# A two-layer graph network: the first node pass is left out and the first edge stage normalises the rows that it gathers

**Profile.** The page is one execution under the profiler, slowest core; times in us unless marked ns, Lnnn a source line. Parts: engine busy times, 40 slices in busy tenths (PEclk is TensorE's granted clock), DMA queues, the critical chain, the costliest instruction groups (busy, mean ns, idle before and its releaser), DMA issues. The chain is left out here.

```text
span 3701.0 us, 113418 instructions
## 1 busy us (share of the span) xinstructions
PE 2852.7 (77%) x41360; PEld 2052.1 (55%) x41360; DVE 2775.7 (75%) x6957; ACT 2629.5 (71%) x6134; POOL 2644.5 (71%) x2086
## 2 busy tenths in 40 slices
PE   0049988988898898888888478888887878886676
PEld 0037777777777777777777334444443444443566
DVE  6657776766776676766666278888888888887898
ACT  6857777777777777777677267777777777775776
POOL 3447777777777877777887368787888878786332
PEclk9999999999999999999999689999999999998888
DMA  9934444444444444444444333333333333332787
GB/s 345 411 128 86 86 86 84 86 84 86 86 85 84 84 86 85 85 84 81 83 81 81 57 62 41 40 40 40 41 40 41 41 40 40 41 41 32 240 288 267
DMA packets 379752, 362.47 MB, mean 98 GB/s; under 512 B 64235, under 2 KB 317952, under 8 KB 379701
## 3 DMA queue, kind: packets, MB, share of 16 engines
q0 software_dynamic: 150528, 128.58, 24.5%
q1 hardware_dynamic: 225898, 231.27, 19.2%
q10 hardware_dynamic: 3274, 2.02, 0.2%
HBM read 156.06 MB, written 154.16 MB: 84 GB/s over the span
## 5 line engine op out<-in xcount | busy, mean ns | idle before, releaser
L500 POOL DMA_INDIRECT hg<-h,g_idx x784 | 781.1, 996 | 256.1 <-issue 247.9
L1491 PE MATMUL psum<-w_rel,hTs 128*128 128x512 f32 x784 | 410.4, 649 | 130.1 <-DVE own_sc L967 112.7
L1491 PE MATMUL psum<-w_rel,hTd 128*128 128x512 f32 x784 | 407.1, 644 | 104.5 <-DVE own_sc L967 90.5
L565 POOL DMA_INDIRECT hg<-x,g_idx x392 | 391.0, 997 | 129.2 <-issue 121.5
L1143 ACT COPY k_blk<-psum 32x1024 f32<-32x1024 f32 x392 | 393.3, 1003 | 84.2 <-PE psum L1325 72.1
L784 DVE TENSOR_TENSOR q_tok<-psum,bq_cols 128x512 f32<-128x512 f32 x196 | 126.3, 686 | 424.6 <-PE psum L1325 406.6
L1130 ACT COPY a_blk<-a_turned 32x1024 f32<-32x1024 f32 x392 | 409.1, 1044 | 9.6
L523 POOL DMA_INDIRECT x<-summed,s_idx x196 | 336.6, 1717 | 103.0 <-issue 75.1
L523 POOL DMA_INDIRECT x<-summed_b,s_idx_b x196 | 332.9, 1699 | 92.7 <-issue 65.4
L478 POOL TENSOR_TENSOR rstd<-var_e,minus_half 128x7 f32<-128x7 f32 x112 | 166.3, 1491 | 293.3 <-DVE var_e L659 269.1
L582 POOL DMA_INDIRECT agg<-summed,s_idx x196 | 313.4, 1599 | 80.1 <-issue 54.3
(11 more groups left out here) (208 smaller groups left out, 7955.1 us busy)
## 6 DMA issues: line engine op xcount, KB each, us to landing
m_dense<-m_strip SPq DMA_DIRECT2D x1568, 32.0 KB
agg<-b_self SPq DMA_DIRECT2D x98, 256.0 KB
k_blk<-in_x SPq DMA_DIRECT2D x28, 448.0 KB, 6.3
x<-k_blk SPq DMA_DIRECT2D x28, 448.0 KB, 6.9
hg<-h,g_idx POOLq DMA_INDIRECT x784
k_blk<-x SPq DMA_DIRECT2D x28, 448.0 KB, 3.8
a_blk<-x SPq DMA_DIRECT2D x28, 448.0 KB, 4.2
a_blk<-in_x SPq DMA_DIRECT2D x27, 448.0 KB, 6.5
```

What stands on the lines that cost most here:

```text
L500: nc.gpsimd.indirect_dma_start(hg[:, 2 * J * u + s, :], None, h1, bass.IndirectOffsetOnAxis(ap=g_idx[:, 2 * J * u + s:2 * J * u + s + 1], ...
L565: nc.gpsimd.indirect_dma_start(hg[:, J * q + j, :], None, x1, bass.IndirectOffsetOnAxis(ap=g_idx[:, J * q + j:J * q + j + 1], axis=0)).the ...
L1491: last = nc.tensor.matmul(y[:, 512 * a:512 * (a + 1)], r_T[u][:, P * j:P * (j + 1)], w_rel[:, 4 * a:4 * (a + 1), :].rearrange("p r o -> p ...
```

**Timings so far.**

| what | value |
|---|---|
| median of 3 runs (lowest, highest) | 3706.82 us (3701.9, 3710.93) |
| the profiled execution, its span | 3702.84 us, 3701.0 us |
| TensorE matmul busy | 2852.7 us (77%) |
| VectorE busy | 2775.7 us (75%) |
| ScalarE busy | 2629.5 us (71%) |
| GpSimd busy | 2644.5 us (71%) |
| first node pass | up to about 204 us |
| first edge stage | about 233 us to about 2055 us |
| second edge stage, last node pass | to about 3400 us, to the end |

**Computes.**

```python
h = jnp.maximum(_layernorm(x, axis=-1), 0.0)          # x: 50000 x 128 float32, no learned scale
# layer 1: attention over the 8 heads of each of 50000 edges
Q, K, V = h @ Wq.T + bq, h @ Wk.T + bk, h @ Wv.T + bv   # 128 -> 8 heads x 32
scores = einsum('ehd,egd->ehg', Q[src], K[dst]) * scale
msg = einsum('ehg,egd->ehd', softmax(scores), V[dst]) + edge_emb[edge_type_3]
x = x + segment_sum(msg @ Wo.T + bo, src)
# layer 2: one of 8 relation matrices for each edge
h = jnp.maximum(_layernorm(x, axis=-1), 0.0)
agg = segment_sum((h @ weight[edge_type_8])[src], dst)
x = x + relu(agg + h @ self_loop_weight + bias)
```

**Patch.** The first node pass goes, and so does h1. x1 becomes a copy of x by ten transfers from DRAM to DRAM. The first edge stage gathers rows of x, one batch earlier than before (body i fetches batch i+3 instead of i+2). VectorE takes the moments of 8 gathered tiles of 128 x 128, ScalarE computes the power -0.5 as Ln and Exp, VectorE normalises the 4 source tiles and ScalarE the 4 target tiles, into a new tile hn, which TensorE turns. The Relu of the sources is in the copy out of PSUM. In the second edge stage Sqrt and VectorE's reciprocal become Ln and Exp on ScalarE.

```diff
-            node_pass(first)
+            def edge_moments(b, u):
+                arrived, biased, here, before = counts(dve, b * 32 + 64 - 32 * u, b - 1, 2 * J * (b + 1), b - 1)
+                dve.wait_ge(const_pool, CONSTS)
+                dve.wait_ge(gathered_d[u], arrived)
+                dve.wait_ge(gathered_s[u], arrived)
+                if is_past(b, 2):
+                    dve.wait_ge(bias_ready, biased)
+                    dve.wait_ge(sources_normal, before)
+                for s in range(2 * J * u, 2 * J * (u + 1)):
+                    nc.vector.bn_stats(row_stats_of[:, s, :], hg[:, s, :]).then_inc(moments_part, 1)
+                dve.wait_ge(const_pool, CONSTS)
+                dve.wait_ge(moments_part, here)
+                for s in range(2 * J * u, 2 * J * (u + 1)):
+                    nc.vector.bn_aggr(row_mv_of[:, s, :], row_stats_of[:, s, :]).then_inc(moments_ready, 1)
+
+            def edge_normal(b, u):
+                before, = counts(dve, b - 1)
+                dve.wait_ge(scale_ready, b + 1)
+                if is_past(b, 2):
+                    dve.wait_ge(targets_normal, before)
+                    dve.wait_ge(hT_psum_s, before)
+                part = slice(2 * J * u + J, 2 * J * (u + 1))
+                nc.vector.scalar_tensor_tensor(row_nbias[:, part], row_mv_of[:, part, 0], -1.0, row_rstd[:, part],
+                                               ALU.mult, ALU.mult).then_inc(bias_ready, 1)
+                for s in range(2 * J * u, 2 * J * u + J):
+                    last = nc.vector.tensor_scalar(hn[:, s, :], hg[:, s, :], row_mv_of[:, s, 0:1], row_rstd[:, s:s + 1],
+                                                   ALU.subtract, ALU.mult)
+                last.then_inc(sources_normal, 1)
...
             def body(i, u):                       # VectorE
-                if exists(i + 2):
-                    gather_rows(i + 2, u)
+                if exists(i + 3):
+                    gather_rows(i + 3, 1 - u)
                 if exists(i - 3):
                     scatter_rows(i - 3, 1 - u)
                 if exists(i - 1):
                     stage_edges(i - 1)
+                if exists(i + 2):
+                    edge_moments(i + 2, u)
                 if exists(i):
                     scores_first(i)
...
                 turn_values(b)                    # in softmax
+                if exists(b + 2):
+                    edge_normal(b + 2, u)
                 dve.wait_ge(ex_ready, b + 1)
...
-                add, fetch = exists(i - 3), exists(i + 2)          # GpSimd
+                add, fetch = exists(i - 3), exists(i + 3)
+                if isinstance(i, int) and i == 3:
+                    pool.wait_ge(x1_set, 16 * (COPIES + 2))
...
+            for part in range(COPIES):                             # ScalarE's queue, COPIES = 10
+                rows = slice(N // COPIES * part, N // COPIES * (part + 1))
+                act.dma_start(x1[rows, :].rearrange("(p k) d -> p (k d)", p=125),
+                              x[rows, :].rearrange("(p k) d -> p (k d)", p=125)).then_inc(x1_set, 16)
...
+            def edge_scales(b, u):                                 # ScalarE, ahead of turned_targets
+                part = slice(2 * J * u, 2 * J * (u + 1))
+                act.wait_ge(moments_ready, 2 * J * (b + 1))
...
+                nc.scalar.activation(row_log[:, part], row_mv_of[:, part, 1], ACT.Ln, bias=eps_col[:]
+                                     ).then_inc(log_ready, 1)
...
+                nc.scalar.activation(row_rstd[:, part], row_log[:, part], ACT.Exp, scale=-0.5).then_inc(scale_ready, 1)
+
+            def edge_normal(b, u):                                 # ScalarE, after edge_out
+                act.wait_ge(bias_ready, b + 1)
...
+                for s in range(2 * J * u + J, 2 * J * (u + 1)):
+                    last = nc.scalar.activation(hn[:, s, :], hg[:, s, :], ACT.Relu, scale=row_rstd[:, s:s + 1],
+                                                bias=row_nbias[:, s:s + 1])
+                last.then_inc(targets_normal, 1)
...
-                nc.vector.reciprocal(rstd[:, part], deviation[:, part]).then_inc(row_scale, 1)
-                dve.wait_ge(row_scale, b + 1)
```

More of the change, by code:

```diff
@@ L47 @@
 SETS = 4
+LN_EXP_SET = 6
 EPS = 1e-5
@@ L71, in build @@
     x1 = nc.dram_tensor("x1", (N + SPARE, D), F32, kind="Internal").ap()
-    h1 = nc.dram_tensor("h1", (ROWS, D), F32, kind="Internal").ap()
     agg = nc.dram_tensor("agg", (N + SPARE, D), F32, kind="Internal").ap()
@@ L125, in build @@
         raw = sb("raw", [P, 4, COLS], I32)
+        hn = sb("hn", [P, 4 * J, D])
+        row_stats_of = sb("row_stats_of", [P, 4 * J, 6])
+        row_mv_of = sb("row_mv_of", [P, 4 * J, 2])
+        row_log = sb("row_log", [P, 4 * J])
+        row_rstd = sb("row_rstd", [P, 4 * J])
+        row_nbias = sb("row_nbias", [P, 4 * J])
         gather_idx = sb("gather_idx", [P, NB, 2 * J], I32)
@@ L265, in __init__ @@
                 self.h_out = [sem(f"{name}_h_out{u}") for u in range(4)]
-        first = NodeSems("first")
-        tail_loaded = sem("tail_loaded")
-        x1_out = [sem(f"x1_out{u}") for u in range(8)]
+        edges_loaded = sem("edges_loaded")
+        moments_part = sem("moments_part")
+        moments_ready = sem("moments_ready")
+        log_ready = sem("log_ready")
+        scale_ready = sem("scale_ready")
+        bias_ready = sem("bias_ready")
+        sources_normal = sem("sources_normal")
+        targets_normal = sem("targets_normal")
         g2idx = sem("g2idx")
@@ L276, in build @@
         row_dev = sem("row_dev")
-        row_scale = sem("row_scale")
+        row_log2 = sem("row_log2")
         row_bias = sem("row_bias")
@@ L323, in build @@
         l_h = [piece(three_d(m_strip), 0, NT), piece(flat(m_dense), 0, NT)]
-        n_h = l_sum = [piece(t, 0, NT) for t in (own_sc, a_tok, vT, three_d(a_turned))]
+        l_sum = [piece(t, 0, NT) for t in (own_sc, a_tok, vT, three_d(a_turned))]
         n_T = [q_tok, v_tok]
@@ L340, in build @@
         TAIL_ROWS = N - (NN - 1) * P * NT - TAIL * NT
-        LOADS = 24
-        PREP_STEPS = 35
+        LOADS = 12
+        EDGE_LOADS = 12
+        COPIES = 10
+        PREP_STEPS = 37
         CONSTS = 8
@@ L356, in _ @@
             sp.dma_start(agg[N + P:N + 2 * P, :], zeros[:]).then_inc(sums_set, 16)
[L358 to L400, removed]
             def move_messages(b):
@@ L486, in node_scales @@
                         node_scale(s, n + u, u)
[L488 to L492, removed]
             nc.gpsimd.memset(flat(k_blk), 0.0).then_inc(blocks_zero, 1)
-            for u in range(4):
-                pool.wait_ge(first.h_out[u], 16 * (NN // 4))
             nc.gpsimd.memset(flat(a_blk), 0.0).then_inc(blocks_zero, 1)
@@ L500, in gather @@
                     nc.gpsimd.indirect_dma_start(
-                        hg[:, 2 * J * u + s, :], None, h1,
+                        hg[:, 2 * J * u + s, :], None, x,
                         bass.IndirectOffsetOnAxis(ap=g_idx[:, 2 * J * u + s:2 * J * u + s + 1], axis=0)
@@ L509, in targets_may_be_gathered @@
                 if is_past(b, 2):
-                    pool.wait_ge(hT_psum_d, before)
+                    pool.wait_ge(targets_normal, before)
             def sources_may_be_gathered(b):
@@ L515, in sources_may_be_gathered @@
                 if is_past(b, 2):
-                    pool.wait_ge(hT_psum_s, before)
+                    pool.wait_ge(sources_normal, before)
             def scatter(b, u, j):
@@ L533, in body @@
                 if fetch:
-                    targets_may_be_gathered(i + 2)
-                    gather(i + 2, u, (J, J + 1))
+                    targets_may_be_gathered(i + 3)
+                    gather(i + 3, 1 - u, (J, J + 1))
                 if add:
@@ L538, in body @@
                 if fetch:
-                    gather(i + 2, u, (J + 2, J + 3))
+                    gather(i + 3, 1 - u, (J + 2, J + 3))
                 if add:
@@ L542, in body @@
                 if fetch:
-                    sources_may_be_gathered(i + 2)
-                    gather(i + 2, u, (0, 1))
+                    sources_may_be_gathered(i + 3)
+                    gather(i + 3, 1 - u, (0, 1))
                 if add:
@@ L547, in body @@
                 if fetch:
-                    gather(i + 2, u, (2, 3))
-            for b in range(2):
+                    gather(i + 3, 1 - u, (2, 3))
+            for b in range(3):
                 targets_may_be_gathered(b)
-                gather(b, b, range(J, 2 * J))
+                gather(b, b % 2, range(J, 2 * J))
                 sources_may_be_gathered(b)
-                gather(b, b, range(J))
-            pool.wait_ge(x1_set, 32)
+                gather(b, b % 2, range(J))
             for i in range(4):
                 body(i, i % 2)
-            with pool.Fori(4, NB - 3, 2) as i:
+            with pool.Fori(4, NB - 5, 2) as i:
                 for u in range(2):
                     body(i + u, u)
```

(87 more changed lines are left out.)

8 lines of the change are left out of this document (removed).

**After the run.** The edit saved 2.6% of the run time.

The changed kernel takes 3611.63 us (median of 4 runs, 3598.92 to 3616.88) against 3708.82 us for the kernel before beside it: ratio 0.9736, 95% interval 0.9707 to 0.9765. That is 97 us less. The forecast was 3613 us. Measured again on another chip, the ratio was 0.9700 (0.9653 to 0.9746).

A forecast was written before the change was run, and what follows sets the result against it. The prediction took the start and the first edge stage's period to decide, with VectorE's loop at about 19.1 us and VectorE pacing the second stage: 3707 - 158 + 78 - 14 = 3613 us, range 3570 to 3675 us.

The forecast's parts named there:

- The start: First edge stage: TensorE's first transpose about 183 us earlier, less 25 us charged for the copy of x, net 158 us less.
- the copies' load on the gathers: Start: copying x, 25.6 MB during the first gathers, charged 25 us for slower gathers and the wait before the first scatter.
- The period: First edge stage: VectorE's loop becomes about 19.1 us; 0.8 us more in each of 98 batches, 78 us more.
- a wait of 4.1 us: First edge stage: VectorE's one real wait per batch in the kernel before, 219.2/54 = 4.1 us, for the queries.
- the 18.3 us that it gave GpSimd's body: First edge stage: GpSimd's share of the loop over two bodies, 18.3 us, before 1.6 us of landing.
- the mean duration of one instruction: First edge stage, VectorE: 8 statistics at 0.28 us and 8 aggregates at 0.154 us, 3.5 us a batch.
- a loop over two bodies: First edge stage: GpSimd's body 18.3 us, landing 1.6, VectorE from moments to next indices 18.3, halved; about 19.1 us.
- The second edge stage: VectorE sets this stage's pace and loses a reciprocal of 0.17 us, 98 times with its wait: about 14 us less.

**Why the prediction of the time held, and where its terms missed.**

**The main cause.** The kernel became faster because the first node pass, which kept TensorE idle until 233 us, is gone: VectorE's first scores product comes at 110.9 us instead of 249.1, 138 us earlier. The rest of the first edge stage gives some 49 us of it back. With the first pass gone and nothing normalised in its place (and the gathers issued one batch later again, as before the change), the kernel took 3576.3 us where the kernel before took 3708.9 us on the same chip, 133 us less; with the normalising it took 3602.6 us there. So the change without its normalising was worth 133 us, and the normalising in the edge stage, with its earlier gathers, cost 26 of them. Most of that cost lies at the start: at batch 4 the kernel without normalising was 35 us ahead of the other one on its chip, at batch 97 44 us.

**The start: right in kind, too large.** The prediction had the first transpose at 50 us and charged 25 us for the copies of x, 158 us gained in all. The transpose came at 80.7 us instead of 233.1, 152 us earlier, so up to there the 158 us were nearly met. But the gain was 138 us at the first scores product and 128 us at batch 4 (183.9 against 312.3 us). The mis-sized term is the copies' load on the gathers: the prediction charged it once, at 25 us that no row gives, and it struck twice. The copies kept the 16 DMA engines busy to 0.99 of 20 to 60 us and until about 107 us. First, eight gathers issued between 31 and 41 us were read only at 76.1 us. Then batch 2's rows, gathered from 81.4 us on, were read at 108.6 us, and VectorE takes their moments ahead of batch 0's scores, for which TensorE's part was done at 96.0 us. With the copies held back until these gathers had landed, that moment moved to 42.9 us and the first transpose to 52.3 us. The next gathers then met the copies, so at batch 4 only 8.6 us of this were left. The program's order has a part in the first delay as well: batch 0's scales were ready at 55.1 us, but VectorE takes batch 1's moments ahead of normalising batch 0, so batch 0 stood until 78.4 us behind gathers that it did not need. No run has the other order. That the gathers of batches 0 and 1 could be read at 52.0 and 76.1 us, before the copies ended at about 107 us, agrees with the Trainium skill, "DMA: Bandwidth & Descriptors", section "Queues, rings and completion order": each DMA engine takes turns between the queues that have work for it, a packet at a time.

**The period: the sign right, the size too large, the reason half right.** The prediction had VectorE given 4.6 us of work against a wait of 4.1 us, and so 0.8 us more in each of 98 batches, 78 us. Its own periods, 18.5 before and 19.1 after, differ by 0.6 us only, 59 us in all; 0.8 is the distance from the 18.3 us that it gave GpSimd's body, for which the rows of the kernel before add up to 18.56. Measured were 0.49 us in each of 93 batches, 46 us, and 0.34 us, 32 us, in the mean of the traces (19.02 over four with the changed loop against 18.68 over two with the old one). Two things were wrong.

First, the moments were priced at the mean duration of one instruction, 0.28 us for a statistic and 0.154 us for an aggregate, 3.5 us in all. Such durations overlap when the instructions follow each other: eight statistics took 1.64 us and eight aggregates 0.64 us. With the bias and four source tiles (1.11 us) the added work was 3.5 us, not 4.6.

Second, a loop over two bodies was named (GpSimd's body, the landing of its gathers, VectorE from the moments to the next indices). It is there: VectorE waited 1.85 us a batch for gathers to land and GpSimd 0.8 us for VectorE, 0.64 of it for indices. With 1.1 us more work on VectorE the period rose by 0.39 us, where a loop of VectorE's own would have given 1.1 us and GpSimd alone nothing. With the moments behind the softmax's subtraction GpSimd's wait for VectorE went and the period fell to 18.76 us. But the added work is not the whole reason. Without any of it the period was still 18.94 us, with practically no wait on GpSimd and with transfers that took longer. Per batch, 600 to 1600 us, from the groups of GpSimd (8 gathers and 4 scatter-adds are the 12 transfers):

| kernel | 12 transfers, us | idle between them, us | sum |
|---|---|---|---|
| before | 14.66 | 3.90 | 18.56 |
| changed | 14.83 | 4.39 | 19.22 |
| moments later | 15.03 | 3.76 | 18.79 |
| nothing normalised | 15.21 | 3.77 | 18.98 |

It is not that rows of x are gathered instead of rows of h1: the kernel before with that alone changed kept 0.9992 of its time. The traces show where the extra time lies. A gather takes mostly 0.98 us and a scatter-add 1.62 us, and a minority takes 0.2 to 1.1 us more. Of these long ones (gathers above 1.2 us, scatter-adds above 1.82) there were 32 of 648 before, 28 of 625 in the changed kernel, 69 of 639 with the moments later and 70 of 633 with nothing normalised; what they took beyond the usual was 0.37, 0.39, 0.70 and 0.90 us a batch. For the last two kernels that is nearly the whole of what their transfers took beyond those before. The last section tells what they ran beside. No run changed their number by itself, so how the 46 us split between the normalising and this stays open.

**The second edge stage: wrong.** 14 us were credited for VectorE's reciprocal (0.17 us 98 times is 17 us), on the step that VectorE sets that stage's pace. The stage took 1301.9 us against 1301.1 in the two profiled executions, and no trace with the reciprocal gone shows the credit: six of them took 1298 to 1323 us, two of the old form 1300 and 1302. VectorE was the busiest engine there (88% before), but it waited about 1.1 us a batch ahead of its statistics, and without the reciprocal 1.4 us. GpSimd's four gathers of 1.00 us and four scatters of 1.60 us with eight gaps of 0.30 us are 12.8 us of a period of 12.9. Putting a reciprocal back gave no slower kernel (ratio 0.9724 against 0.9736 and 0.9700 without it), within an interval of plus or minus some 14 us.

**The sum.** -158, +78 and -14 come to -94 us, from 3707 us to 3613. In the two profiled executions the parts were about -128, +46, -7 (the last batches' drain) and, for the rest, 0: together -90 us, from a span of 3701.0 to 3611.3 us; the medians differ by 97. The gain at the start, taken at batch 4, was overrated by 30 us and the loss in the loop by 32 us, and the credit of 14 us that did not come stands against 7 us of drain that nobody forecast. So the closeness of the total is in good part luck. That the gain at the start is much larger than what the loop gives back was right.

**What to carry to other kernels.**

A pass that doesn't overlap the pipeline behind it is worth most of its length when its work fits into waits of that pipeline: here the first scores product came 138 us earlier after a pass of about 204 us. But count the copy that it leaves behind, since it loads the same DMA engines as the first gathers. Price a burst of small instructions from the length of a burst in the timeline, not from the mean of one. Put added work where the engine has what it needs: ahead of the scores product the moments waited 1.85 us a batch for the newest gather and held GpSimd up; behind the softmax's subtraction they waited 1.3 us and GpSimd no longer waited for them. An engine that is busy for 88% of a stage need not set its pace: look for the wait that a removed instruction would only lengthen.

**What the runs showed of the hardware that was not expected.**

GpSimd's indirect transfers are mostly of one length, 0.95 to 0.99 us for a gather and 1.6 us for a scatter-add, with some 0.2 to 1.1 us longer. All of the long ones run beside an instruction of VectorE that takes both of its inputs from SBUF, most often the product into a_tok. The timeline of the changed kernel:

```profile
995.08 1.23 DVE L773 TENSOR_TENSOR a_tok<-pr,own_edge 128x1024 f32<-128x1024 f32 x1
995.40 2.40 POOL L485 DMA_INDIRECT x<-summed_b,s_idx_b  x1 [0.30 <-issue]
996.43 1.25 DVE L796 STREAM_TRANSPOSE a_turned<-a_tok 128x1024 f32<-128x1024 f32 x1
998.10 0.99 POOL L462 DMA_INDIRECT hg<-in_x,g_idx  x1 [0.30 <-issue]
```

Between 600 and 1600 us of the nine traces 353 of 5696 transfers were long. All 353 overlapped one of three instructions with two SBUF inputs (the product into a_tok, the product into earlier, the softmax's subtraction into cen), as only 2169 of all 5696 did. In the changed kernel it was the product into a_tok for 25 of 28. What counts there is when the transfer begins: gathers begun 0.1, 0.4, 0.6 and 0.9 us after this product began took about 1.95, 1.68, 1.50 and 1.18 us, so that all ended about 2.1 us after it began, while the transfers begun before it kept their usual length or nearly so. In other traces some begun before such an instruction were long too (26 of 70 without normalising). So how the phases of the two engines meet changes GpSimd's time, by 0.23 to 0.90 us a batch in these traces. The second edge stage shows the same: in two executions of the changed kernel it had 13 and 45 long transfers of 784, which took 6 and 22 us beyond the usual, and lasted 1302.5 and 1316.4 us. This was read from the traces and not tried by itself. The Trainium skill, "SBUF — State Buffer", section "Who interferes with whom", says that a VectorE instruction with two SBUF inputs contends with a GpSimd instruction that reads SBUF. The overlaps agree with it; no run here took such an instruction away.

The ten copies from DRAM to DRAM moved 25.6 MB between about 22 and 107 us, 300 GB/s by the bytes of x alone, with the 16 DMA engines busy to 0.99.
